# Seven instead of six in three rotations, P·V one key tile later, and a wider wait before the transposes, in an eight-core attention and FFN layer

## What was changed

There are three edits. (1) The DMA pools `dx` and `dwp` have seven semaphores each in place of six; a seventh `rstd` tile is allocated and not used. (2) `eS` has seven buffers in place of six, and the product with `V` runs six key tiles behind the scores in place of five. (3) Before stage 4, TensorE waits for VectorE and ScalarE to have finished all of row tile 6 (then all of row tile 7), in place of VectorE's residual add of that tile alone.

```diff
-DMA_POOLS = {"dx": [f"dx{i}" for i in range(6)],
-             "dwp": [f"dwp{i}" for i in range(6)],
+DMA_POOLS = {"dx": [f"dx{i}" for i in range(7)],
+             "dwp": [f"dwp{i}" for i in range(7)],
...
-            rstd = [... for i in range(6)]
+            rstd = [... for i in range(7)]
...
-            eS = [E2(nc.sbuf_tensor(f"eS{i}", [128, NQ], BF16)) for i in range(6)]
+            eS = [E2(nc.sbuf_tensor(f"eS{i}", [128, NQ], BF16)) for i in range(7)]
...
                 def emit_av(kt):
-                    kb = kt % 6
+                    kb = kt % 7
...
                 for kt in range(RT_F):
-                    kb = kt % 6
+                    kb = kt % 7
...
-                    if kt >= 5:
-                        emit_av(kt - 5)
+                    if kt >= 6:
+                        emit_av(kt - 6)
...
+                emit_av(RT_F - 6)
                 emit_av(RT_F - 5)
...
-                if q >= RT_O - 2:
-                    cadd = P.cnt["sdv"]
...
                 if q == RT_O - 2:
-                    c6 = cadd
-
-            c7 = cadd
+                    c6 = (P.cnt["sdv"], P.cnt["sac"])
+
+            c7 = (P.cnt["sdv"], P.cnt["sac"])
...
-            P.raw_wait("pe", [("sdv", c6)])
+            P.raw_wait("pe", [("sdv", c6[0]), ("sac", c6[1])])
...
                 if q == 1:
-                    P.raw_wait("pe", [("sdv", c7)])
+                    P.raw_wait("pe", [("sdv", c7[0]), ("sac", c7[1])])
```

More of the change, by code:

```diff
@@ L244, in _section @@
             mv = [E1(nc.sbuf_tensor(f"mv{i}", [128, 2], F32)) for i in range(2)]
-            rstd = [E1(nc.sbuf_tensor(f"rstd{i}", [128, 1], F32)) for i in range(6)]
+            rstd = [E1(nc.sbuf_tensor(f"rstd{i}", [128, 1], F32)) for i in range(7)]
             nbias = [E1(nc.sbuf_tensor(f"nbias{i}", [128, 1], F32)) for i in range(2)]
```

## What the kernel has to compute

```python
x = hidden_states                                  # (4, 2048, 2048) float32
a = layernorm(x)
q = rms_norm(a @ wq_a) @ wq_b                      # 16 heads, 64 plain + 64 rotated
ckv = a @ wkv_a                                    # 64 compressed + 64 shared rotated key
kv = rms_norm(ckv[..., :64]) @ wkv_b               # per head: 64 key, 64 value
p = softmax(q @ k.T * 128 ** -0.5)                 # per head, 2048 keys, not causal
x = x + layernorm((p @ v) @ wo)
b = layernorm(x)
gates = softmax(top2(b @ gate_w.T + gate_b))       # 8 LoRA experts of rank 16
f = b @ W.T + bias + lora(b, gates)
x = x + layernorm(f)
```

## Baseline

| | us |
|---|---|
| time, median of 2 runs | 823.36 (823.34 to 823.37) |
| time of the profiled execution | 822.03 |
| its span on the slowest core (core 3) | 820.5 |
| TensorE matmul busy | 599.9 (73%) |
| VectorE busy | 412.6 (50%) |
| ScalarE busy | 404.9 (49%) |
| exp `eS<-psS`, 256 of 1022 ns | 247.2 busy, 53.5 idle before |
| scores `psS`, both halves | 198.2 busy, 12.6 idle before |
| product with V `psO`, both halves | 194.4 busy, 5.5 idle before |

### One profiled run, no edit

The page is one execution under the profiler, slowest core; times in us unless marked ns, Lnnn a source line. Parts: engine busy times, 40 slices in busy tenths (PEclk is TensorE's granted clock), DMA queues, the critical chain, the costliest instruction groups (busy, mean ns, idle before and its releaser), DMA issues.

```text
span 820.5 us, 9737 instructions; the slowest of 8 cores (812.7 to 820.5 us)
## 1 busy us (share of the span) xinstructions
PE 599.9 (73%) x3056; PEld 282.1 (34%) x3056; DVE 412.6 (50%) x694; ACT 404.9 (49%) x585; POOL 40.8 (5%) x67
## 2 busy tenths in 40 slices
PE   0356567649888888888988887964661549999991
PEld 0245444403333333333333333321221534444440
DVE  1555566344444444444444441575886751534543
ACT  0577777628887888888788875021213210000000
POOL 2700000010000000000000000200000000000000
PEclk9975665759999999999999999986985869999996
DMA  8933341069800000000000000995444001234231
GB/s 172 230 119 109 105 153 52 0 97 169 146 1 1 1 0 1 1 1 1 1 1 1 0 1 1 206 227 208 155 177 181 1 7 20 103 154 153 103 153 53
DMA packets 15585, 67.02 MB, mean 82 GB/s; under 512 B 5800, under 2 KB 5808, under 8 KB 9392
## 3 DMA queue, kind: packets, MB, share of 16 engines
q0 software_dynamic: 10624, 32.85, 18.1%
q1 hardware_dynamic: 4912, 33.56, 11.9%
HBM read 65.70 MB, written 16.78 MB: 101 GB/s over the span
## 4 chain that ended last, share of the span: by engine, by line
PE 47%; DVE 23%; ACT 10%; DMA 10%; issue 8%; DVEq 1%; POOL 0%; ACTq 0%; POOLq 0%; SPq 0%
PE psF L1031 14%; PE psO L627 6%; PE psO L630 6%; PE psS L641 5%; PE psS L644 4%; DMA xmid<-xre 2%; DMA Wt<-wt 2%; DMA wqkva_b<-wqkva 2%; DVE woL L614 2%; DVE recB L611 2%; DMA ktwt_b<-ktwt 2%; ACT den_r L674 2%; DVE st6b L754 2%; DVE st6c L808 2%; ACT lnb L343 2%
## 5 line engine op out<-in xcount | busy, mean ns | idle before, releaser
L649 ACT ACTIVATE eS<-psS 128x1024 bf16<-128x1024 f32 x256 | 247.2, 1022 | 53.5 <-PE psS L644 51.3
L1031 PE MATMUL psF<-Wt,lnT 128*128 128x512 bf16 x512 | 114.5, 385 | 0.7 <-DVE xaT L950 0.7
L641 PE MATMUL psS<-QX,cT 128*128 128x512 bf16 x256 | 99.1, 387 | 12.6 <-ACT eS L649 10.7
L627 PE MATMUL psO<-eS,V 128*65 128x512 bf16 x256 | 97.3, 380 | 5.5 <-DVE woL L614 5.5
L644 PE MATMUL psS<-QX,cT 128*128 128x512 bf16 x256 | 99.1, 387 | 0.0
L630 PE MATMUL psO<-eS,V 128*65 128x512 bf16 x256 | 97.1, 379 | 0.0
L785 PE MATMUL psW<-wo_b,woL 128*128 128x512 bf16 x256 | 66.4, 426 | 35.3 <-DVE xre L798 31.7
L759 ACT ACTIVATE rstdb<-mvb,eps_b 128x1 f32<-128x1 f32 x16 | 4.7, 294 | 154.0 <-DVE mvb L757 154.0
L363 PE MATMUL psP<-ident_b,lnb 128*128 128x128 bf16 x256 | 30.0, 283 | 64.6 <-ACT slab L371 33.4
L1031 PEld LDWEIGHTS psF<-Wt,lnT 128*128 128x128 bf16 x512 | 50.1, 99 | 64.3 <-issue 7.4
L754 DVE BATCH_NORM_STATS2 st6b<-psF 128x6 f32<-128x512 f32 x32 | 19.9, 686 | 69.3 <-PE psF L1047 69.3
(11 more groups left out here) (124 smaller groups left out, 739.1 us busy)
## 6 DMA issues: line engine op xcount, KB each, us to landing
xtmp<-x_full SPq DMA_DIRECT2D x16, 1024.0 KB, 4.9
Wt<-wt POOLq DMA_DIRECT2D x16, 512.0 KB, 19.8
xre<-x_full SPq DMA_DIRECT2D x8, 1024.0 KB, 6.0
xmid<-xre POOLq DMA_DIRECT2D x8, 1024.0 KB, 4.7
xre<-xmid SPq DMA_DIRECT2D x8, 1024.0 KB, 4.8
out<-xre POOLq DMA_DIRECT2D x8, 1024.0 KB, 4.1
wo_b<-wo POOLq DMA_DIRECT2D x1, 4096.0 KB, 31.3
wqkva_b<-wqkva POOLq DMA_DIRECT2D x1, 768.0 KB, 18.0
```

The source lines that it names most:

```text
L627: e.matmul(psO[0:65, 0:512], Vsb[kt][:, h * 65:(h + 1) * 65], eS[kb][:, 0:512], start=(kt == 0), stop=(kt == RT_F - 1), skip_group_check=True)
L641: e.matmul(psS[ks][:, 0:512], cT[:, kt * 128:(kt + 1) * 128], QX[hb][:, 0:512], start=True, stop=True)
L649: lambda e, kb=kb, ks=ks: e.activation(eS[kb][:, :], psS[ks][:, 0:1024], AF.Exp, scale=SCALE))
L1031: inst = e.matmul(psF[qb][:, c * 512:(c + 1) * 512], lnT2[q][:, t * 128:(t + 1) * 128], Wt_sb[t][:, c * 512:(c + 1) * 512], start=(t == 0) ...
```

## On the chip

The changed kernel takes 821.57 us (median of 39 runs) against 823.29 us for the kernel before (38 runs). The profiled execution took 821.86 us with a span of 820.3 us on its slowest core, core 7.

A forecast was written before the change was run, and what follows sets the result against it. The prediction took the path at the start to run through two loads on one queue, ktwt then wqkva. Start -2.5 us, attention 0 and wider wait 0 gave 823.4 - 2.5 = 820.9 us, range 817.0 to 824.5.

The forecast's parts named there:

- -2.5 us from the start: Stage 1: wqkva no longer waits for ktwt's landing, only queues behind it; stage 1 shifts by -2.5 us.
- nothing from the attention: Attention: the extra key tile of lag moves one product per head, removes nothing; 0, give or take 0.1 us per head.
- nothing from the wider wait: Before stage 4: first transposes move from 612.99 to 618.87, evicted only from 631.33; 10 us of slack remain, sum 0.
- the turnaround between the two loads: Start, ktwt to wqkva: the 0.56 us gap plus some 2 us of preparing and landing, taken as -2.5 us.
- The step behind it: Start: the bytes remain and the DMA engines are nearly full, so only the turnaround between the loads is taken.
- The risk that was named: Attention: the product taken from the boundary cannot be hidden, 0.43 us per head (7), while early wqkva gains nothing: 830 us.

## Review

### Why the prediction was right, and where it was too large

The prediction was -2.5 us from the start, nothing from the attention and nothing from the wider wait; the kernel became 1.6 us faster (ratio 0.9981, interval 0.9973 to 0.9989), inside the range and at two thirds of the size.

**The main cause is the order of two loads at the start.** With seven load semaphores in the rotation, the load of the projection weights wqkva waits for wqbaug's landing and not for ktwt's, and goes out at 14.0 us in place of 20.7. With the semaphores alone changed the kernel took 0.9981 of the time before (0.997 to 0.9992), all of the gain; with everything changed but wqkva held back again until ktwt had landed it took 1.0 (0.9991 to 1.001), none of it. The first projection starts within 0.1 to 0.2 us of wqkva's landing on nearly every core, and with the load held back to 26.6 us the kernel became 2.9 us slower, so this landing is on the path. The sixteen memsets of V, which stand behind the load in GpSimd's program, move with it in all of these runs (they end at 30.0 us in place of 36.4 in the mean), so no run tells the two apart; but the traces show no engine waiting for them, and the first V tile is written over at 55.5 us at the earliest. What the landing can give is bounded: before the change TensorE waited 2.0 us for it in the mean of the cores, 5.0 us on the worst and nothing on two, since the transposes of the second x tile end only at 34 to 35 us.

**The mis-sized term is the turnaround between the two loads: taken as 2.5 us, it brought 1.6 us of time.** The step behind it was right: the engines are full, the bytes stay, and only the gap between ktwt's landing and wqkva's first bytes can be saved. The load goes out 6.7 us sooner and takes 6.4 us longer in the mean of the cores (22.3 against 15.9 us). It stands behind ktwt in its queue and moves next to nothing before 20 us, and the x tiles on the other queue hold 54% of the engines from 14 to 20 us and 60% from 20 to 26 us (53% and 61% before). To the gap of 0.56 us that the trace showed, the forecast added an estimate of 2 us for preparing and landing, for which it had no row. A reason why so little came is that the gap was not idle: from 20 to 26 us a core moved 1.56 MB before and 1.58 MB after in the mean, so the engines had other bytes to move. How the rest of the 2.5 us was lost is not shown. In the profiles the three kernels with the old order have wqkva landed at 36.5 us in the mean of the cores and at 39.0 to 40.0 on the last; the two with the new order at 36.3 and 35.3 in the mean and 39.2 and 36.4 on the last. That is 0.7 us sooner in the mean and 1.7 us sooner on the last core, which fits the 1.6 us; but one core differs from another by 5 us in one execution, so five profiles are few. The spans over all runs say the same: with the semaphores alone changed, the mean of the cores became 0.9 us shorter and the slowest core 1.5 us. So a little over half of the gain is common to the cores, and the rest is that the slowest core lies less far behind the others; why it does stays open. One execution alone, as the 820.5 and 820.3 us of the two profiled spans, would have shown nothing.

**The attention gives nothing, as forecast.** With the lag alone the ratio was 0.9999 (0.9988 to 1.001). At a head boundary TensorE changed one wait for another (0.39 us for woL before the first product, 0.32 us for an exp before the seventh scores), and the product that was put off stands in the tail, where ScalarE's wait before `den_r` (the read of the sums of the exps, behind the head's last product) went from 1.57 to 2.00 us. The forecast left out the first head, which has no woL to wait for: there the product had run in a gap that TensorE had to wait out anyway, and the head took 0.4 us longer with the lag alone. The other heads mostly won some 0.07 us each, which pays that back: from the first scores to the last `den_r` it took 325.8 us with the lag alone and 326.0 before.

**The wider wait before the transposes gives nothing, as forecast.** The transposes start at the end of ln2b of row tile 6, 615.94 us on core 3, and ScalarE evicts the first at 628.25. Before, 18.3 us lay between the first transposes and their eviction, and TensorE then idled 17.2 us; after, they are 12.3 and 11.2 us. So 6 us of slack were spent and 11 are left, where the forecast counted 10. No run made this edit alone; that it costs nothing is read from this timeline and from the run with all but the order of wqkva, which stayed at 1.0 with the wait in it.

**The risk that was named did not come, and one that was not named lay near.** The slow end of the forecast had each head pay for its put-off product. The real danger was at the start: with ten semaphores wqkva landed 5 us sooner than before and the kernel stayed at 0.9997 (0.9987 to 1.0006), because the memsets behind it in GpSimd's program then ran over VectorE's scaling of wqbaug, which lasted from 14.90 to 23.1 us. The first projection, which needs what VectorE does next, started at 38.7 us on every core, against 36.7 in the mean and 39.1 on the last core before. The mean span of the cores grew by 1.8 us and that of the slowest shrank by 0.5. The memsets were not moved away in any run, so what ten semaphores would give without them is open. With seven, wqkva waits for the landing of that same wqbaug, so the memsets start at 15.81, 0.8 us after the scaling is done. The gain of seven is partly an accident of which load they make it wait for.

### What to carry to other kernels

A semaphore rotation is a hidden order between loads: write down which load each one waits for, and look at the one that the first matmul needs. Where the DMA engines are full, as here, an earlier issue moved the landing by a part of the turnaround, not by the time of the issue. The landing can also move because another load moves: with ten semaphores it came 5 us sooner, by the trace mostly because an x tile was loaded later (from 26 to 32 us the x tiles held 8% of the engines in place of 36%). And look at what the waiting engine has to finish first, since that bounds what the landing can give. Before a load is moved in a queue, look at what stands behind it on the issuing engine and what waits for the loads that it now overtakes: both moves that looked better here than the change (first in the queue, no waits at all) gave 10 us more and nothing.

Lag between two products of one engine pays only where it takes away a wait; here the put-off product returned in a tail that ScalarE waits for, and the sum was zero.

### What the runs showed of the hardware

A bf16 VectorE instruction from SBUF to SBUF took 1.01 us alone and 8.20 to 10.08 us on the eight cores when it came while GpSimd ran a row of sixteen memsets of 0.9 us each; it ended 0.8 us after the last memset on all eight, though it began between 13.0 and 14.9 us. VectorE's statistics of the x tiles, over which the memsets lie in the changed kernel (2.47 us for four with the memsets running from 15.81 to 30.39 us), were not slowed. The Trainium skill, "SBUF — State Buffer", section "SBUF: two separate sides", says that GpSimd and certain VectorE instructions share one pair of ports by an exclusive lock, held for a whole instruction. The trace agrees that it is exclusive, and differs in one thing: VectorE did not get its turn between two memsets but waited for the last of them.

One and the same load landed between 34.0 and 39.0 us on the eight cores of one execution, and the cores' spans then lay between 812.7 and 820.5 us. When all waited for something that no DMA decides, as with ten semaphores, the first projection started at 38.7 us on every core; the spans still lay between 816.4 and 822.6 us, so the start is only a part of what sets the cores apart.
